# Ordering the transfers of a decoder's load queue: waits between key stacks and contexts, and wide weights in 512 KB pieces

**Profile.** How to read it: one execution, slowest core, us unless ns; L and a number is a source line. 1 busy time by engine, 2 the same in 40 slices (tenths; PEclk the granted TensorE clock), 3 DMA queues, 4 the chain that set the end, 5 groups by cost and what they waited for, 6 DMA issues and landing times.

```text
span 627.7 us, 14171 instructions; the slowest of 8 cores (617.2 to 627.7 us)
## 1 busy us (share of the span) xinstructions
PE 542.5 (86%) x5993; PEld 361.4 (58%) x5993; DVE 341.5 (54%) x672; ACT 332.8 (53%) x630; POOL 207.7 (33%) x168
## 2 busy tenths in 40 slices
PE   3979987876889989899889689988788898998997
PEld 2344855444557667776367453435566677566566
DVE  1598342664655677523479234663674573753663
ACT  2222454234456556557968417995346464377372
POOL 1693321453545360660239960000054700000000
PEclk9687698978889899999999697998999998899998
DMA  8610155445635456428000010003720807100000
GB/s 253 223 48 2 50 120 145 129 106 131 176 93 140 122 161 162 188 85 312 2 2 2 1 33 1 1 1 105 263 91 9 101 3 89 14 2 2 2 2 3
DMA packets 14100, 52.97 MB, mean 84 GB/s; under 512 B 4428, under 2 KB 4684, under 8 KB 12886
## 3 DMA queue, kind: packets, MB, share of 16 engines
q1 hardware_dynamic: 14038, 52.07, 30.3%
HBM read 44.18 MB, written 7.89 MB: 83 GB/s over the span
## 4 chain that ended last, share of the span: by engine, by line
PE 49%; DVE 20%; ACT 12%; DMA 8%; POOL 6%; issue 5%; SPq 0%; ACTq 0%; DVEq 0%; POOLq 0%
PE PS L256 48%; POOL WB L1130 3%; DMA R<-ctxt 2%; DMA R<-ctx 2%; DVE MX L2163 2%; POOL WB L1131 2%; DMA W<-small 2%; DVE MX L1026 1%; ACT R L1381 1%; ACT R L1389 1%; ACT RS L320 1%; DVE KS L704 1%; DMA k_halves<-R 1%; ACT KS L1187 1%; DVE PX L534 1%
## 5 line engine op out<-in xcount | busy, mean ns | idle before, releaser
L1026 DVE TENSOR_REDUCE MX<-PS 128x1 f32<-128x500 f32 x96 | 63.4, 673 | 38.5 <-PE PS L256 38.0
L256 PE MATMUL PS<-IDH 128*128 128x256 f16 x514 | 71.1, 282 | 0.0
L256 PEld LDWEIGHTS PS<-QS,KS 97*125 97x125 f16 (+1 forms) x480 | 44.6, 143 | 25.4 <-ACT QS L963 7.6
L256 PEld LDWEIGHTS PS<-IDH 128*128 128x128 f16 x514 | 51.0, 104 | 12.7 <-issue 3.7
L256 PE MATMUL PS<-QS,KS 97*125 97x112 f16 (+1 forms) x480 | 48.5, 228 | 8.9 <-ACT QS L963 4.6
L256 PE MATMUL PS<-KS,QS 96*128 96x500 f16 (+1 forms) x120 | 45.6, 393 | 5.0 <-DVE MX L1026 2.7
L256 PE MATMUL PS<-QS,WB 128*128 128x448 f16 (+1 forms) x240 | 46.6, 313 | 2.4 <-ACT QS L963 2.4
L714 POOL TENSOR_TENSOR KS<-KS 128x500 f32<-128x500 f32 x24 | 29.8, 1243 | 54.9 <-DVE KS L704 54.9
L1868 POOL TENSOR_SCALAR WB<-WB 128x512 f32<-128x512 f32 x8 | 12.6, 1579 | 100.6 <-ACT DG L1856 83.2
L704 DVE TENSOR_TENSOR KS<-PS,KS 128x500 f32<-128x500 f32 x48 | 31.8, 671 | 21.1 <-PE PS L256 21.1
L256 PE MATMUL PS<-R,WSO 128*128 128x500 f16 x126 | 38.4, 428 | 2.8 <-POOL R L711 2.6
(11 more groups left out here) (374 smaller groups left out, 1193.5 us busy)
## 6 DMA issues: line engine op xcount, KB each, us to landing
KS<-k_halves SPq DMA_DIRECT2D x26, 375.0 KB, 6.7
k_halves<-R SPq DMA_DIRECT2D x10, 750.0 KB, 3.6
R<-ctxt SPq DMA_DIRECT2D x9, 750.0 KB, 9.8
R<-ctx SPq DMA_DIRECT2D x8, 750.0 KB
WB<-big SPq DMA_DIRECT2D x1, 4096.0 KB, 15.4
WB<-big SPq DMA_DIRECT2D x4, 1024.0 KB, 15.6
WB<-big SPq DMA_DIRECT2D x2, 1536.0 KB, 9.7
W<-small SPq DMA_DIRECT2D x1, 2280.5 KB, 11.9
```

The costliest lines, as they stand in the source:

```text
L256: return PE.matmul(out_, l, r, start=start, stop=stop, skip_group_check=skip)
L1026: V.tensor_reduce(MX[:, u1, c:c + 1], PS[:, MAX_BANKS[c % len(MAX_BANKS)], 0:500], AX.X, ALU.max).then_inc(sem("m_done"), 1)
```

**Timings so far.**

| what | value |
|---|---|
| time, median of 3 runs | 632.7 us (628.94 to 635.1) |
| the profiled execution: its own time, span of its slowest core | 629.71 us, 627.7 us |
| spans of the 8 cores | 617.2 to 627.7 us |
| busy share of the span: TensorE, VectorE, ScalarE, GpSimd | 86%, 54%, 53%, 33% |
| DMA engines: bytes moved, share of 16 engines' span | 52.07 MB, 30.3% |
| chain that ended last: share of DMA | 8% |
| on that chain by line: transposed context, context | 2.5%, 2.4% |
| a context, plain or transposed; a piece of a key stack | 750 KB; 375 KB |
| the experts' weights: size, issue to landing | 4096 KB, 15.4 us |

**Task.**

```python
x = x + _L0_attn_ref(_layernorm(x), ...)
x = x + _L0_xattn_ref(_layernorm(x), ctx_1024, Wq, Wkv, Wout)
x = x + _L0_ffn_ref(_layernorm(x), ..., Wq, Wk, Wv, ..., Wo, ..., w1, b1, w2, b2)
...
def _L0_xattn_ref(x, xmel, Wq, Wkv, Wout):
    q = (x @ Wq.T).reshape(B, T, H, D)
    kv = (xmel @ Wkv.T).reshape(B, S, 2, H, D)
    q = _rope(q, jnp.arange(T))
    k = _rope(kv[:, :, 0], jnp.arange(S))
    v = kv[:, :, 1]
    scale = (C // H) ** (-0.25)
    scores = jnp.einsum('bthd,bshd->bhts', q * scale, k * scale)
    attn = jax.nn.softmax(scores, axis=-1)
    out = jnp.einsum('bhts,bshd->bthd', attn, v).reshape(B, T, C)
    return out @ Wout.T
```

**Patch.** A key stack's third piece is issued only when the first two have landed. In the pipeline the whole stack of slot b+3 must have landed before anything behind it is issued, a transposed context waits for the stack of its parity and for the plain context ahead of it, and the plain context of slot 2 waits for the stack of slot 1. The wide weight loads become pieces of 1024 columns (512 KB), and each piece with an even number waits until all pieces ahead of it have landed; the counts that their readers wait for grow with the number of pieces. No transfer is added or resized but these, and the order of issue stays.

```diff
--- before.py
+++ after.py
@@ -780,6 +780,8 @@
 
             sp.wait_ge(sem(f"k_out{slot % 2}"), 16 * (slot // 2 + 1))
             for n in range(3):
+                if n == 2:
+                    sp.wait_ge(sem(f"k_in{slot % 2}"), 16 * (3 * (slot // 2) + 2))
                 sp.dma_start(ks0(slot)[R0 * n:R0 * (n + 1)],
                              kscr[slot % 2, :, K_HALF[n], :].rearrange("(g p) n -> p g n", p=R0)
                              ).then_inc(sem(f"k_in{slot % 2}"), 16)
@@ -811,6 +813,8 @@
                     sp.wait_ge(sem("scratch_out"), 16 * 2)
                 if has_b:
                     if 0 <= b < B - 4:
+                        sp.wait_ge(sem(f"k_in{b % 2}"), 16 * 3 * (b // 2 + 1))
+                        sp.wait_ge(sem("ctx_in"), 16 * (3 if G_SLOT.get(2) is None else 4))
                         load_ctxt(sp, b + 4)
                     keep_keys(sp, b + 3)
 
@@ -818,6 +822,7 @@
                     need(sp, "m_ready", 12 if b < 0 else 0)
                     stack_queries(b + 3)
                     stack_keys(sp, b + 3)
+                    sp.wait_ge(sem(f"k_in{(b + 3) % 2}"), 16 * 3 * ((b + 3) // 2 + 1))
                 if b in (-1, 3):
                     load_ctx(sp, 3 if b < 0 else 4)
                 if b == 5:
@@ -1064,7 +1069,7 @@
         def split_proj(pool, n):
             src = BAT["wv"] - n // 2 * 1024 + n % 2 * CHUNK
             raw, halves = WB[:, src:src + CHUNK], chunk_halves(src + 1024)
-            pool.wait_ge(sem("proj_in"), 16)
+            pool.wait_ge(sem("proj_in"), 48)
             link(pool, "pool_chain", G.tensor_scalar(raw, raw, SPLIT_GAIN, None, ALU.mult))
             link(pool, "pool_chain", G.tensor_copy(halves[:, 0], raw))
             G.tensor_tensor(halves[:, 1], raw, halves[:, 0], ALU.subtract).then_inc(sem("proj_split"), 1)
@@ -1115,7 +1120,7 @@
 
         def split_expert_act(act, i):
 
-            act.wait_ge(sem("big0_in"), 32)
+            act.wait_ge(sem("big0_in"), 16 * 9)
             if i >= 4:
                 act.wait_ge(sem("proj_split"), 6 + i - 3)
             else:
@@ -1354,7 +1359,7 @@
                                   PT[:, b % 2, g * 128 + 64 * h:g * 128 + 64 * h + S])
                 last.then_inc(sem("l0f_o"), 1)
             pe.wait_ge(sem("l0f_oc"), B)
-            pe.wait_ge(sem("big0_in"), 32)
+            pe.wait_ge(sem("big0_in"), 16 * 9)
             for g in range(8):
                 last = mm(bank(2), WB[:, g * 128:(g + 1) * 128], OA[:, g, :], g == 0, g == 7)
             last.then_inc(sem("l0f_proj"), 1)
@@ -2346,7 +2351,10 @@
             if end == NBIG:
 
                 sp.wait_ge(*x_is(2))
-            sp.dma_start(WB[:, place:place + end - first], big0[:, first:end]).then_inc(sem(signal), 16)
+            for n, a in enumerate(range(first, end, 1024)):
+                if n and n % 2 == 0:
+                    sp.wait_ge(sem(signal), 16 * (n + (b == 9)))
+                sp.dma_start(WB[:, place + a - first:place + a - first + 1024], big0[:, a:a + 1024]).then_inc(sem(signal), 16)
 
         @block.sync
         def _(sp):
@@ -2373,6 +2381,7 @@
             stack_keys(sp, 0)
             keep_keys(sp, 1)
             stack_keys(sp, 1)
+            sp.wait_ge(sem("k_in1"), 16 * 3)
             load_ctx(sp, 2)
             x0_sp(sp)
 
```

**Outcome.** The edit cost 2.7% of the run time.

The changed kernel took 649.9 us in the median of four runs, the kernel before 633.9 us in its four: ratio 1.0266, interval 1.0203 to 1.0328, so 16 us slower. The forecast was 637.5 us, at most 649. The ratio and its interval leave out one run of the changed kernel, 661.3 us, in which two cores of one die were slower at a lower granted clock.

The account below looks back on a forecast made before the run. The prediction placed the effect on the chain where the transfer queue feeds the first cross-attention, with overlap there removed. Terms +4 +2 -1 = +5 us on 632.7 gave 637.5 us, range 624 to 649.

Parts of the forecast that it names:

- The first serial stretch: First cross-attention, from about 138 us: stack and two contexts one after another take 20 us, ending 4 us later (+4 us).
- The later steps: Next units, waits from 161.32 us: next transposed context at 177, 1 us for each of two or three units (+2 us).
- The wide weights in pieces: Wide weight load from 276.79 us: eight pieces end at 311, ahead of GpSimd's expert splitting at 323.39, no cost.
- The gain of 1 us at the second context: Context copy at 82.22 us: third piece held back until the other two have landed, 1 us gained (-1 us).
- strongest counter-case: Head transfers run far faster with fewer outstanding; contexts land 5 and 4 us earlier, 624 us; faster by over 1%: 0.21.

**Why the prediction was wrong.**

The cause: the new waits turned a chain of transfers that overlapped into one in which each waits for the one ahead, so each transposed context lands late. ScalarE works in a fixed order and stands at the cut of that context; behind the cut stand the exponentials that TensorE waits for and the next keys, whose stack the next context waits for. So the chain is closed into a loop, and its length, not the matrix work, sets the step of the cross-attention's pipeline. In one step of the changed kernel, from the key write at 167.45 us to the next at 190.64 us, the loop reads as follows: 3.70 us to issue the key write and six query pieces, 11.07 us for the stack in two parts, 5.12 us for the transposed context, 3.30 us until ScalarE and GpSimd have finished the keys. That is 23.19 us, where the kernel before had steps of 19 to 21 us. Shown by runs is that the waits inside the steps and the split stack make the loss together: without either the time is within 1% of before. That the loop closes through the keys is read from the chain, and a run with ScalarE's order changed gave back about half.

ScalarE's wait for transposed contexts rose from 5.7 us to 20.2 us (medians of the eight cores), beside a loss of 16 us (649.9 for 633.9). It is a sign of the lateness and not its price: without the waits inside the steps ScalarE still waited 12 us, and with the third piece freed 13 us, at times within 1% of before. TensorE shows the loss more directly. For the same 1555 matmuls, from the key write of slot 2 to that of slot 7, it took 116.0 us for 102.4 (medians of the eight cores again). Its idle time rose from 13.5 to 23.4 us and its busy time from 89.8 to 92.9 us, while its granted clock there fell from a share of 0.88 to 0.90 to one of 0.82 to 0.85. So about 10 of the 13.6 us are waiting, and about 3 are the same matmuls taking longer at the lower clock.

Point by point:

- **The first serial stretch, priced at +4 us: right in kind, a little small.** A stack, a plain context and a transposed context one behind another were put at 20 us. They took 5.32 + 4.49 + 7.89 + 4.20, 21.9 us, and that step grew by 5.4 us. The plain context was the term mis-sized, 7.89 us for 5.
- **The later steps, priced at +2 us: the step that failed.** The transfers were priced well (6 + 4 + 5 us against 6.32 + 4.24 + 5.12), and the context was seen to land just when it is wanted. But the lateness was counted as 1 us in each of two or three steps. A late context delays the next keys, and with them the next stack and context, so each step takes the loop's length: +1.9, +2.5 and +1.7 us, and 1.9 more in the step behind them, 8.0 us. With only ScalarE's order changed, the keys ahead of the cut of the context, the kernel took 645.1 us with all its waits, so part of the cost came that way.
- **The wide weights in pieces, priced at nothing: right.** With the wide loads whole again the kernel took 652.0 us, as slow as with the pieces. Their issue took 20.28 us from 301.97 us, and GpSimd's expert splitting began at 340.70 us.
- **The gain of 1 us at the second context: not there.** The forecast read a 14.79 us transfer on the chain as a wait of TensorE. TensorE's own waits in that stretch, 60 to 130 us of the kernel before, have this line (us in total, times, longest):

```profile
PE PS L256 <- DMA R<-ctx: 0.7, 1, 0.7
```

  The length on the chain is that of the transfer; TensorE had other work in it. So a transfer on the chain is not one that an engine stood waiting for all along: here it was 0.7 of 14.79 us. The wait within the stack of slot 0 instead held the queue, and with it the next key write. This is the chain of the changed kernel there:

```profile
88.51 16.10 DMA KS<-k_halves
104.63 0.30 SPq L785
104.97 5.15 DMA k_halves<-R
```

  The key write went out right behind the third piece, and the step to it took 33.3 us for 29.7. With the third piece issued freely it took 29.7 us again. The next step gave 2.3 us back, so the two steps together lost 1.3 us where 1 us was to be gained. The Trainium skill, DMA: Bandwidth & Descriptors, section "Anatomy of one DMA — SWDGE (gpsimd) path", says that a semaphore wait takes place on the issuing sequencer, ahead of dispatch, and not in the DMA engines; the trace agrees for SyncE's queue too: it issued nothing from the second piece until the first two had landed, 16.10 us.

Why neither half of the waits did it alone: with the waits for whole stacks and contexts taken out the kernel took 637.9 us (1.0020 of before, 0.9983 to 1.0057), and with only the third piece freed 639.4 us (1.0050, 1.0012 to 1.0087). By these ratios and the 1.0266 of the whole change, on 633.9 us, the first brings back 15.6 us and the second 13.7 us, far more together than the 16 us lost. The first opens the loop. The second shortens it: with the third piece freed one turn, from 182.12 to 202.29 us, took 20.2 us, about the step of the kernel before (19 to 21 us). Only both together pass that floor.

Fewer transfers in flight did make each faster, as the forecast's strongest counter-case (624 us) had supposed: 4.8 us for 6.7 for a stack's piece, 5.1 us for 9.8 for a transposed context. It did not pay, since the parts now stand one behind another and their sum counts: the stack of slot 2 and the two contexts behind it took 17.25 us from 137.06 us in company before, and 22.45 us from 141.69 us after.

**What to carry to other kernels.**

A wait put into a queue's order to thin out its traffic adds the latencies of what it separates, and it holds everything behind it. Ahead of such a change, follow the chain from the last transfer through the engines' program order back to the first one: if it closes on itself, add up one turn and compare it with the step; beyond that floor, each microsecond is paid in every step. Read what an engine stood still for from its own waits, not from the length of a transfer that stands on the chain; and compare the idle and busy time of the busiest engine over the same work, as a wait of another engine can be paid for by nobody: ScalarE's waits of 12 and 13 us were left in kernels within 1% of before.

**What the runs showed of the hardware that was not expected.**

A plain context on 125 partitions moved at half the rate of a transposed one of the same size on 128. The windows of the changed kernel's slowest core show both alone in flight (busy times of the engines, then the granted clock as a share, the share of the 16 DMA engines that was busy, GB/s):

```profile
core 0: us, PE busy (x) PEld busy (x) DVE busy (x) ACT busy (x) POOL busy (x), PEclk, DMA share, GB/s
152.30:159.80 7.50, 2.62 (x61) 2.18 (x59) 2.39 (x5) 1.23 (x3) 1.13 (x1) 0.89 0.29 105
160.30:164.00 3.70, 0.00 (x0) 0.00 (x0) 0.00 (x0) 0.00 (x0) 0.00 (x0) 0.50 0.60 208
```

The plain context had 0.29 of the DMA engines busy and 105 GB/s (7.89 us in all), the transposed one 0.60 and 208 GB/s (4.20 us). With the third piece freed the same pair ran at 96 GB/s (0.28) and 192 GB/s (0.61). The Trainium skill, DMA: Bandwidth & Descriptors, section "Why a DMA increments its semaphore by 16 and not by 1", says that a transfer is split over the largest number of engines, at most 16, that divides the slowest dimension of both its sides; for 125 rows an estimate by it is 5 of 16, 0.31, and the trace agrees with 0.29. For 128 rows the same estimate is all 16; the 0.60 neither shows nor excludes that, as it is a mean of busy time. No run here changes the number of partitions, so that they are the reason is not shown.

In the second window every engine stood still for the context, and TensorE's granted clock there was 0.50, its lower level of 1.2 GHz; its last group of matmuls had started at 154.48 us. The first four matmuls behind the gap took 0.67 us, where four of the same shape took 0.39 us ahead of it (start, us, then as in the queue's lines, with the idle time ahead of them in brackets):

```profile
153.65 0.39 PE L256 MATMUL PS<-QS,KS 97*125 97x112 f16 x4
165.27 0.67 PE L256 MATMUL PS<-QS,KS 97*125 97x112 f16 x4 [10.35 <-ACT SQ L973]
```

In a step further on, with TensorE busy all through the window, it stood at the full 2.4 GHz:

```profile
204.80:208.30 3.50, 3.50 (x78) 3.13 (x76) 2.74 (x6) 1.54 (x4) 1.13 (x1) 1.00 0.63 222
```
